# Buffers reordered by size, the last group finished in halves, and SyncE waiting for the scatters

## The diff under test

The small buffers (`ident`, biases, `eps`, index and statistics tables) are declared after the large ones. So every large buffer starts on a multiple of 1024 bytes in its partition; before, 512 bytes of `ident` stood ahead of the weights, and 16, 1024 and 4 bytes of `b1_col`, `b2_row` and `eps` ahead of `hold`. `rows_before` lets rows be scattered one step earlier at the end, and the last step takes the rows of group 47 in its second quarter. The last group's scans, root and scale run on halves of the group. The waits for the landed scatters go from GpSimd to SyncE.

```diff
 def rows_before(u):
     evenly = GROUPS * TILES * (u - FILL_STEPS) // (LAST + 2 - FILL_STEPS)
-    return evenly if u > LAST + 1 else min(evenly, TILES * (u - 3))
+    return min(evenly, TILES * max(u - 2, 0)) if u < LAST + 2 else evenly
...
-        ident = sb("ident", [P, P], F32)
         w1_hi = sb("w1_hi", [P, KC, HIDDEN], F32R)
         w1_lo = sb("w1_lo", [P, KC, HIDDEN], F32R)
         w2_hi = sb("w2_hi", [P, HC, FEAT], F32R)
         w2_lo = sb("w2_lo", [P, HC, FEAT], F32R)
-        b1_col = sb("b1_col", [P, HC], F32)
-        b2_row = sb("b2_row", [P, FEAT], F32)
-        eps = sb("eps", [P, 1], F32)
         hold = sb("hold", [P, HOLD, TILES, FEAT], F32)
-        ends_same = sb("ends_same", [1, EROWS], F32)
-        carry = sb("carry", [EROWS, 1], F32)
...
-        take = sb("take", [P, GROUPS, 2 * TILES], I32)
-        put = sb("put", [P, GROUPS, TILES], I32)
-        inv_deg = sb("inv_deg", [P, GROUPS, TILES], F32)
         xi = sb("xi", [P, 2, TILES, FEAT], F32)
...
         sums = sb("sums", [P, MC, GROUP], F32)
+        node = sb("node", [P, SLOTS, NODE_ROWS, FEAT], F32)
+        ident = sb("ident", [P, P], F32)
+        b2_row = sb("b2_row", [P, FEAT], F32)
+        b1_col = sb("b1_col", [P, HC], F32)
+        eps = sb("eps", [P, 1], F32)
...
+        def row_parts(u, phase):
+            rows = finished_rows(u, phase)
+            return parts(rows) if u <= LAST else [[], rows[:-TILES], [], rows[-TILES:]]
...
             scatter_steps(step)                    # SyncE
+            for slot in range(HOLD):
+                sp.wait_ge(scattered[slot], 16 * TILES * len(range(slot, GROUPS, HOLD)))
...
             scatter_steps(step)                    # GpSimd
-            for slot in range(HOLD):
-                pool.wait_ge(scattered[slot], 16 * TILES * len(range(slot, GROUPS, HOLD)))
...
             scatter_steps(step)                    # ScalarE; last_root is edge_root on two tiles
-            edge_root(LAST, 0)
-            for t in range(TILES):
-                final_row(LAST, t)
+            for half in range(2):
+                last_root(half)
+                for t in range(2 * half, 2 * half + 2):
+                    final_row(LAST, t)
...
             def turn_back(s, par, half):           # TensorE
-                if half == 0:
+                if s == LAST:
+                    pe.wait_ge(summed, MC * s + MC * (half + 1))
+                elif half == 0:
                     pe.wait_ge(summed, MC * s + MC)
-                bank = l2[:, par, half].rearrange("p (t f) -> p t f", f=FEAT)
+                if s == LAST:
+                    pe.wait_ge(y_done, 2 * s)
+                bank = l2[:, 1 if s == LAST else par, half].rearrange("p (t f) -> p t f", f=FEAT)
...
+            def last_sums(half):                   # VectorE
...
+                cut = slice(half * GROUP // 2, (half + 1) * GROUP // 2)
+                before_cut = (half * GROUP // 2 - 1) % GROUP
+                for m in range(MC):
+                    dve.wait_ge(summed, MC * (LAST - 1 + half) + m + 1)
+                    nc.vector.tensor_tensor_scan(
+                        sums[:, m, cut], same[:, 0, cut], l2[:, 0, m, cut], sums[:, m, before_cut:before_cut + 1],
+                        ALU.mult, ALU.add).then_inc(summed, 1)
...
-            scatter_steps(step)                    # VectorE; last_stats, last_scale: the old ones on two tiles
-            edge_scale(LAST, 0)
+            for u in range(FILL_STEPS, LAST + 1):
+                step(u, u % 2, "scatter")
+            edge_scale(LAST - 1, 1)
+            last_sums(0)
+            last_sums(1)
+            for half in range(2):
+                rows_before_norm(LAST, 0, half)
+                last_stats(half)
+            last_scale(0)
+            last_scale(1)
```

More of the change, by code:

```diff
@@ L134, in gnn_residual_layernorm @@
         sums = sb("sums", [P, MC, GROUP], F32)
+        node = sb("node", [P, SLOTS, NODE_ROWS, FEAT], F32)
[3 more added lines that the diff above has]
+        eps = sb("eps", [P, 1], F32)
+        ends_same = sb("ends_same", [1, EROWS], F32)
+        carry = sb("carry", [EROWS, 1], F32)
+        take = sb("take", [P, GROUPS, 2 * TILES], I32)
+        put = sb("put", [P, GROUPS, TILES], I32)
+        inv_deg = sb("inv_deg", [P, GROUPS, TILES], F32)
         e_stats = sb("e_stats", [P, 2, TILES, 3], F32)
@@ L138, in gnn_residual_layernorm @@
         e_shift = sb("e_shift", [P, GROUPS, TILES], F32)
-        node = sb("node", [P, SLOTS, NODE_ROWS, FEAT], F32)
         n_stats = sb("n_stats", [P, SLOTS, NODE_ROWS, 3], F32)
@@ L359, in step @@
                 blocks = parts(step_blocks(u, phase))
-                rows = parts(finished_rows(u, phase))
+                rows = row_parts(u, phase)
                 if phase == "fill" and live(u):
@@ L440, in edge_root, with last_root @@
                     .then_inc(e_root, 1)
+            def last_root(half):
+                act.wait_ge(e_var, LAST + half + 1)
+                tiles = slice(2 * half, 2 * half + 2)
+                nc.scalar.activation(e_std[:, 0, tiles], e_stats[:, 0, tiles, 2], ACT.Sqrt, bias=eps[:, :],
+                                     scale=1.0 / FEAT)\
+                    .then_inc(e_root, 1)
             def final_row(s, t):
-                act.wait_ge(e_ready, s + 1)
+                act.wait_ge(e_ready, s + 1 + (t // 2 if s == LAST else 0))
                 row = hold[:, s % HOLD, t]
@@ L726, in segment_sums @@
                         .then_inc(summed, 1)
+            def last_sums(half):
+                if half == 0:
+                    dve.wait_ge(l2_done, HC * LAST + HC)
+                    dve.wait_ge(same_in[0], landed(LAST, 0, 16))
+                    wait(dve, turned_back, 2 * LAST)
+                cut = slice(half * GROUP // 2, (half + 1) * GROUP // 2)
[5 more added lines that the diff above has]
+                        ALU.mult, ALU.add).then_inc(summed, 1)
             def rows_before_norm(s, par, half):
@@ L748, in edge_stats, with last_stats, last_scale @@
                 last.then_inc(e_var, 1)
+            def last_stats(half):
+                dve.wait_ge(y_done, 2 * LAST + half + 1)
+                tiles = slice(2 * half, 2 * half + 2)
+                pair_stats(e_stats[:, 0, tiles], hold[:, LAST % HOLD, tiles]).then_inc(e_var, 1)
+            def last_scale(half):
+                dve.wait_ge(e_root, LAST + half + 1)
+                tiles = slice(2 * half, 2 * half + 2)
+                nc.vector.reciprocal(e_rstd[:, LAST, tiles], e_std[:, 0, tiles]).then_inc(e_inv, 1)
+                dve.wait_ge(e_inv, LAST + half + 1)
+                nc.vector.scalar_tensor_tensor(out=e_shift[:, LAST, tiles], in0=e_stats[:, 0, tiles, 1], scalar=-1.0,
+                                               in1=e_rstd[:, LAST, tiles], op0=ALU.mult, op1=ALU.mult)\
+                    .then_inc(e_ready, 1)
             def edge_scale(s, par):
```

## What the kernel has to compute

```python
x_i = x[tgt]; x_j = x[src]                       # 25000 edges, sorted by tgt; 50000 nodes of 256 features
feat = concatenate([x_i, x_j - x_i], axis=-1)
msg = relu(feat @ W1 + b1) @ W2 + b2             # 512 -> 512 -> 256
out = segment_sum(msg, tgt, num_segments=50000)
deg = segment_sum(ones, tgt, num_segments=50000)
result = layernorm(x + out / (deg + 1e-8), axis=-1)
```

## Baseline

| | |
|---|---|
| median of 3 runs | 1017.41 us (1016.7 to 1020.44) |
| the profiled execution: its time, its span | 1017.7 us, 1015.9 us |
| busy, share of the span | PE 95%, PEld 77%, DVE 71%, ACT 62%, POOL 68% |
| DMA | 181.04 MB moved, 178 GB/s on the mean |

### One profiled run, no edit

How to read it: one execution, slowest core, us unless ns; L and a number is a source line. 1 busy time by engine, 2 the same in 40 slices (tenths; PEclk the granted TensorE clock), 3 DMA queues, 4 the chain that set the end, 5 groups by cost and what they waited for, 6 DMA issues and landing times. The chain is left out here.

```text
span 1015.9 us, 14146 instructions
## 1 busy us (share of the span) xinstructions
PE 960.7 (95%) x4715; PEld 787.0 (77%) x4715; DVE 720.0 (71%) x1335; ACT 631.9 (62%) x1234; POOL 686.2 (68%) x711
## 2 busy tenths in 40 slices
PE   2689999999999999999999999999999999999990
PEld 1578888888888888878888888888888888888880
DVE  5779889889889889866666566565665666656652
ACT  3877777777777777765555555555555555555552
POOL 6557657666566666567777777777777777777624
PEclk9899999999999999999999999999999999999995
DMA  7999899899988988822222332333333333333211
GB/s 233 306 333 305 308 302 314 294 305 302 316 297 311 312 291 303 286 75 73 77 84 84 97 88 90 97 96 92 102 95 94 103 96 97 100 102 98 87 35 51
DMA packets 65557, 181.04 MB, mean 178 GB/s; under 512 B 14245, under 2 KB 22074, under 8 KB 65484
## 3 DMA queue, kind: packets, MB, share of 16 engines
q1 hardware_dynamic: 35416, 108.99, 30.4%
q0 software_dynamic: 28224, 69.34, 23.0%
q10 hardware_dynamic: 1844, 1.81, 0.6%
HBM read 110.91 MB, written 76.94 MB: 185 GB/s over the span
## 5 line engine op out<-in xcount | busy, mean ns | idle before, releaser
L535 PE MATMUL l<-xt_hi,w_hi 128*128 128x512 f32 (+1 forms) x784 | 327.9, 418 | 0.9 <-DVE h_lo L712 0.9
L537 PE MATMUL l<-xt_lo,w_hi 128*128 128x512 f32 (+1 forms) x784 | 311.4, 397 | 0.0
L539 PE MATMUL l<-xt_hi,w_lo 128*128 128x512 f32 (+1 forms) x784 | 308.4, 393 | 0.0
L432 ACT ACTIVATE h_hi<-l,b_col 128x512 fp32r<-128x512 f32 x196 | 134.6, 687 | 268.9 <-PE l L539 268.3
L712 DVE TENSOR_TENSOR h_lo<-l,h_hi 128x512 fp32r<-128x512 f32 x196 | 135.3, 690 | 196.6 <-ACT l L433 196.6
L338 POOL DMA_INDIRECT out_dram<-hold,put x196 | 201.8, 1029 | 80.7 <-issue 54.2
L331 POOL DMA_INDIRECT xi<-in_x_dram,take x196 | 192.5, 982 | 84.4 <-issue 43.9
L331 POOL DMA_INDIRECT xj<-in_x_dram,take x196 | 191.0, 975 | 53.8 <-issue 47.8
L413 ACT ACTIVATE node<-node,n_shift,n_rstd 128x256 f32<-128x256 f32 x294 | 155.1, 594 | 47.7 <-DVE n_shift L648 47.7
L539 PEld LDWEIGHTS l<-xt_hi,w_lo 128*128 128x128 f32 x784 | 148.1, 189 | 35.9
L535 PEld LDWEIGHTS l<-xt_hi,w_hi 128*128 128x128 f32 x784 | 148.8, 190 | 28.9 <-DVE h_lo L712 1.5
(11 more groups left out here) (72 smaller groups left out, 890.5 us busy)
## 6 DMA issues: line engine op xcount, KB each, us to landing
node<-in_x_dram SPq DMA_DIRECT2D x97, 512.0 KB, 6.1
out_dram<-node SPq DMA_DIRECT2D x97, 512.0 KB, 4.4
same<-same_dram SPq DMA_DIRECT2D x49, 128.0 KB, 3.3
xi<-in_x_dram,take POOLq DMA_INDIRECT x196, 3.3
xj<-in_x_dram,take POOLq DMA_INDIRECT x196, 3.0
out_dram<-hold,put POOLq DMA_INDIRECT x196, 2.4
hold<-in_L_gnn_W_dram ACTq DMA_DIRECT2D x1, 1024.0 KB, 12.2
hold<-in_L_gnn_W_dram ACTq DMA_DIRECT2D x1, 512.0 KB, 16.7
```

Source lines behind the costliest of these rows:

```text
L432: nc.scalar.activation(h_hi[:, c], l1[:, c % 2], ACT.Relu, bias=b1_col[:, c:c + 1])
L535: nc.tensor.matmul(l1[:, c % 2, cut], w1_hi[:, k, cols], xt_hi[:, par, k, cut], start=(k == 0), stop=False)
L537: nc.tensor.matmul(l1[:, c % 2, cut], w1_hi[:, k, cols], xt_lo[:, par, k, cut], start=False, stop=False)
L539: last = nc.tensor.matmul(l1[:, c % 2, cut], w1_lo[:, k, cols], xt_hi[:, par, k, cut], start=False, stop=(k == KC - 1))
```

## Measured

The kernel now needs 0.58% less time.

| | before | after |
|---|---|---|
| median | 1019.3 us (6 runs, 1016.7 to 1020.48) | 1013.23 us (6 runs, 1011.0 to 1015.74) |
| ratio, 95% interval | | 0.9942, 0.993 to 0.9955 |
| the profiled execution: its time, its span | 1017.7 us, 1015.9 us | 1011.0 us, 1009.2 us |
| PE, POOL busy | 95%, 68% | 94%, 69% |

The median of before is now of six runs, three of them new. By the ratio the change takes 5.9 us off (4.6 to 7.1).

The account below looks back on a forecast made before the run. TensorE was taken to bound the kernel until about 990 us, with GpSimd's scatters ending it. From 1017.4 us, 1.5 us up to the last scatter and 1.4 us behind it came off, giving 1014.5 us, range 1004 to 1018.5.

Parts of the forecast that it names:

- Until about 990 us the kernel is bound by TensorE.: Before the ending: TensorE busy 100.00 of 100 us between 840 and 940 us at full granted clock, DMA share 0.32.
- The new placement was put at zero: Up to about 990 us: moving the buffers was given no gain, and called the part known least about.
- Faster operand reads: TensorE's matmuls under the new addresses: would show as several us less; reason for the longer range, no chance of its own.
- The ending was to win 1.5 us up to the last scatter: Behind 990 us: smaller scatter backlog and halves of the last group end the last scatter near 1003.4 instead of 1004.92.
- SyncE waiting for the scatters was to win 1.4 us: Behind the last scatter, 11.0 us: GpSimd closes its program while the last rows land; 1.4 us, under the landing's 2.4.
- The sum, 1014.5 us,: Whole kernel: 1017.4 us less 1.5 up to the last scatter and less 1.4 behind it.
- the likeliest case: Whole kernel: time within 0.5% of before, chance 0.68; faster by over 0.5% had 0.25, slower by over 0.5% 0.07.

## Review

### Why the prediction was right in its range and wrong on the placement

The main cause of the measured 5.9 us is the ending: with the old placement put back and only the ending new, the kernel took 1015.78 us, 0.9962 of before (0.9951 to 0.9973), 3.9 us less. The rest, 2.1 us in the traces from the first turn of sums to the last matmul of layer 2, is what is left of a larger gain of the placement.

- **"Until about 990 us the kernel is bound by TensorE."** Right for the kernel before: steps of 19.42 us with TensorE full. After the change it holds in the first 20 steps only, the fill. In the steps behind, where the edge rows are scattered, GpSimd had little room left, and a TensorE that was 1.4% faster ran into it.
- **The new placement was put at zero, since no row showed an engine held back by an address.** This step failed. Faster operand reads were named as possible and the range was stretched for them, but the sum had no term for them. A TensorE that is busy all the time doesn't show that its matmuls could be shorter. With the streamed operands (the transposed inputs and the hidden values, each as a high and a low part) on a multiple of 128 bytes a matmul of 512 columns in layer 2 costs 0.227 us from start to start instead of 0.233, and a fill step 19.15 us instead of 19.42; with those four buffers alone moved by 32 bytes it is 19.39 again, by 64 bytes 19.20. The fill gains 4.9 us. The Trainium skill, SBUF — State Buffer, section Specifications (TRN2), gives cachelines of 16 bytes that want two hits each for full bandwidth. Starts at 0, 32 and 64 bytes are alike by that, and the measured steps of 19.15, 19.39 and 19.20 us decide that they are not.
- **Where most of that gain went.** The scatter steps became longer, 19.54 instead of 19.42 us on the mean, which gave 3.2 us back. With faster steps GpSimd's DMA issues meet VectorE's add of two SBUF operands (the gathered rows and b2), and one that starts while the add runs takes up to 2.08 us instead of 1.02. GpSimd then has no idle time left (at most 0.31 us between two issues, before above 1 us nine times); the gathers start late, and TensorE waits for them. With the add replaced by a copy on ScalarE (b2 left out), no issue took longer than 1.03 us, the steps took 19.15 us and the kernel took 1001.61 us. The Trainium skill, SBUF — State Buffer, section Who interferes with whom, says that a VectorE instruction with two SBUF inputs contends with a GpSimd instruction that reads SBUF; the trace agrees, all 26 long issues start while the add runs. It came with the step's length: of the 26 scatter steps 13 were long (over 19.8 us) at 19.15 us a step, nine with the operands 64 bytes off (19.20 us), none with them 32 bytes off (19.39 us) and none before. Which issue meets the add is a matter of phase; how the phase settles was not traced further.
- **The ending was to win 1.5 us up to the last scatter.** Right: from the last matmul of layer 2 to the end of that scatter's issue 14.95 to 13.60 us, 1.35. Before, a backlog of scatters kept GpSimd busy to the end; after, the four scatters of the last group set the end, VectorE lost its idle 0.75 us, and GpSimd waited 1.12 us for the first of these rows. What the smaller backlog and the halves of the last group each give was not tested apart.
- **SyncE waiting for the scatters was to win 1.4 us.** Right in kind, small in size: from the last scatter's issue to the end 10.98 to 9.12 us, 1.9; with the waits put back on GpSimd alone it was 11.02 again. GpSimd's closing DRAIN takes 8.9 us. With the waits on GpSimd it starts 1.9 us behind the last issue's end, when they are over; with the waits on SyncE it ends 8.9 us behind that issue's end. So the win is the whole time from that issue's end to the end of the waits, and not a part of the landing.
- **The sum, 1014.5 us,** lies 1.3 us from the measured 1013.23, and that is partly luck: before had been measured 1.9 us low (1017.41 us in the first three runs, 1019.3 in six), which nearly makes up for the 2.1 us of the placement that the sum left out. The forecast gain was 2.9 us, the measured one twice that, and the likeliest case, a difference within 0.5%, was missed by a little (0.58%).

### What to carry to other kernels

An engine that is busy all the time can still be made faster by where its operands start; for float32r matmuls as here, put the streamed operands on a multiple of 64 bytes, better 128, and read the distance between starts, not the printed durations. Before a faster engine is counted on, add up the next engine's work for one step: here GpSimd, at some 15 issues a step, had room in 19.42 us and, with its stretched issues, none in 19.15. Here it was a matter of phase whether VectorE's add held up GpSimd's issues for long, and a change of 1.4% on TensorE turned its cost on. Let an engine that has nothing else to do wait for the last landings: here that was worth 1.9 us.

### What was not expected of the hardware

- The start of a streamed operand changes the pace of float32r matmuls at the same granted clock of 1.00: 19.15 us for a fill step at a multiple of 128 bytes, 19.20 at 64 behind one, 19.39 at 32 behind one; a true multiple of 1024 brings nothing more (19.15).
- A GpSimd DMA issue that starts 0.06 us into a VectorE add of 1.22 us takes 2.04 us instead of 1.02: it ends 0.88 us behind the add's end. One that began 0.16 us ahead of the add, in the kernel before, took its 1.02 us.
- The span ends 9.1 us behind the last scatter's issue when SyncE waits for the landing, and 11.0 us when GpSimd does. A DRAIN of GpSimd's sequencer makes up 8.9 us of it; with the waits on GpSimd it starts 1.9 us behind that issue's end, without them it ends 8.9 us behind it.
